# Wide attention: two projections ahead of the scores; narrow attentions: shared constants, early and late keys and values

**Profile.** The page is one execution under the profiler, slowest core; times in us unless marked ns, Lnnn a source line. Parts: engine busy times, 40 slices in busy tenths (PEclk is TensorE's granted clock), DMA queues, the critical chain, the costliest instruction groups (busy, mean ns, idle before and its releaser), DMA issues. The chain is left out here.

```text
span 1998.8 us, 43905 instructions
## 1 busy us (share of the span) xinstructions
PE 1785.8 (89%) x16273; PEld 1146.5 (57%) x16273; DVE 1149.5 (58%) x2464; ACT 831.1 (42%) x2103; POOL 600.6 (30%) x1057
## 2 busy tenths in 40 slices
PE   4899878999999999859976999989999988998697
PEld 3455553677777777656763444445777764554343
DVE  6677666555555556462465555544222255776886
ACT  2455435555555554425441333334333333444232
POOL 3556327222222222200113444410000024553440
PEclk9899969999999999959986999998999987999898
DMA  4000030000000000011010000000000010000001
GB/s 105 2 3 3 34 108 6 6 4 7 6 4 7 7 4 4 1 42 42 1 39 6 2 2 2 2 1 1 1 0 0 0 42 2 3 2 2 0 0 42
DMA packets 47707, 27.16 MB, mean 14 GB/s; under 512 B 10928, under 2 KB 44592, under 8 KB 47536
## 3 DMA queue, kind: packets, MB, share of 16 engines
q1 hardware_dynamic: 42800, 24.64, 4.4%
q10 hardware_dynamic: 4736, 0.15, 0.1%
HBM read 22.69 MB, written 2.10 MB: 12 GB/s over the span
## 5 line engine op out<-in xcount | busy, mean ns | idle before, releaser
L701 DVE TENSOR_REDUCE neg_max<-scores 128x8 f32<-128x1024 f32 x192 | 234.7, 1224 | 143.1 <-PE scores L523 68.9
L1701 POOL TENSOR_TENSOR probs<-probs,inverse 128x512 f32<-128x512 f32 x128 | 133.1, 1039 | 367.0 <-DVE inverse L1901 367.0
L496 PE MATMUL scores<-k_diag,q_all 32*128 32x512 f32 x768 | 225.5, 679 | 6.6 <-DVE neg_max L701 2.8
L638 ACT ACTIVATE probs<-turned 128x1024 f32<-128x1024 f32 x128 | 131.0, 1023 | 224.2 <-PE turned L538 224.2
L510 PE MATMUL turned<-q_diag,k_all 32*128 32x512 f32 x768 | 222.1, 654 | 0.8 <-ACT probs L638 0.7
L1835 ACT ACTIVATE probs<-scores,neg_max 128x128 f32<-128x128 f32 x512 | 181.1, 388 | 4.0 <-DVE neg_max L1893 4.0
L1402 ACT ACTIVATE hidden_f<-hb_f,b_f 128x512 f32<-128x512 f32 x128 | 87.4, 688 | 128.0 <-PE hb_f L1349 127.7
L1826 ACT ACTIVATE heads_t<-heads 128x512 f32<-128x512 f32 x64 | 38.2, 597 | 222.6 <-PE heads L1764 222.6
L1893 DVE TENSOR_REDUCE neg_max<-scores 128x8 f32<-128x1024 f32 x64 | 78.4, 1224 | 85.9 <-PE scores L1748 85.8
L1358 PEld LDWEIGHTS yb_f<-w_f,hidden_f 128*128 128x128 f32 x1024 | 119.2, 192 | 14.8 <-issue 14.6
L1358 PE MATMUL yb_f<-w_f,hidden_f 128*128 128x128 f32 x1024 | 119.3, 275 | 0.0
(11 more groups left out here) (289 smaller groups left out, 3683.9 us busy)
## 6 DMA issues: line engine op xcount, KB each, us to landing
ctx_t<-in_ctx_t_dram SPq DMA_DIRECT2D x24, 256.0 KB, 2.8
w_f<-in_L_ffn_W_dram SPq DMA_DIRECT2D x16, 256.0 KB, 3.1
x_state<-in_x_dram SPq DMA_DIRECT2D x4, 512.0 KB, 7.7
ctx_t<-in_ctx_t_dram SPq DMA_DIRECT2D x16, 128.0 KB, 2.1
out_dram<-x_state SPq DMA_DIRECT2D x4, 512.0 KB, 5.4
w_f<-in_L_ffn_We_dram SPq DMA_DIRECT2D x1, 1024.0 KB, 6.7
taps_f<-in_L_ffn_conv_w_dram SPq DMA_DIRECT2D x1, 768.0 KB, 6.4
w_e_f<-_ffn_expert_weights_dram SPq DMA_DIRECT2D x1, 512.0 KB, 4.4
```

The lines of the kernel that those rows point to most:

```text
L496: last = nc.tensor.matmul(scores[pair][:, (g % 2) * 512:(g % 2 + 1) * 512], cols(q_all, b, S)[quad_rows(g), :], k_diag[quad_rows(g), b % 2 ...
L638: nc.scalar.activation(probs[:, b % 2, pair, :], turned[:, :], ACT.Exp, **bias).then_inc(s["exp_done"], 1)
L701: v.tensor_reduce(neg_max[:, b % 2, 8 * pair:8 * pair + 8], scores[pair][:, :].rearrange("p (h k) -> p h k", k=S), axis=X_AXIS, op=ALU.max ...
L1701: nc.gpsimd.tensor_tensor(p4, p4, inverse[:, n % 2, CH * h:CH * h + CH].unsqueeze(2).to_broadcast([P, CH, S]), ALU.mult).then_inc(s["prob_ ...
```

**Timings so far.**

| what | value |
|---|---|
| time, median of 3 runs | 1998.58 us (1997.14 to 1999.11) |
| profiled execution, its time / its span | 2000.68 / 1998.8 us |
| TensorE matmul busy | 1785.8 us (89%) |
| VectorE / ScalarE / GpSimd busy | 1149.5 / 831.1 / 600.6 us |
| first and last mask matmul of the wide attention (L1743) | 356.2 and 833.9 us |
| copies of a group by ScalarE: turned x (L617) / queries (L623) | 0.60 / 0.69 us |
| first turned x copied, first scores, narrow attentions 1 and 4 | 26.5 and 53.6 us; 1626.1 and 1652.2 us |
| ScalarE after its square root, attention 1 | 1.76 us and 0.45 us of mask loads issued, from 22.73 us on |

**Task.**

```python
x = x + tanh(g_xattn[0]) * attention_16_heads_of_8 (layernorm(x), ctx, key mask)
x = x + tanh(g_ffn[0])   * linear experts, top-k
x = x + tanh(g_xattn[1]) * attention_16_heads_of_64(layernorm(x), ctx, causal)
x = x + tanh(g_ffn[1])   * experts with a capacity
x = x + tanh(g_xattn[2]) * attention_16_heads_of_8 (layernorm(x), ctx, pair mask, only the 27 strongest queries of a head)
x = x + tanh(g_ffn[2])   * gelu experts
x = x + tanh(g_xattn[3]) * attention_16_heads_of_8 (layernorm(x), ctx)
x = x + tanh(g_ffn[3])   * quantised layer with a depthwise convolution
```

**Modification.** In the wide attention every step's first two projections, not one, go ahead of the scores on TensorE, with their copies on ScalarE and VectorE ordered to suit; VectorE does the residual, the statistics and the normalisation ahead of the maximum. In the narrow attentions the constant tiles are made once, in the set-up of the kernel. The keys and values of the first two groups are computed ahead of the queries; the queries' loop then runs alone, with two PSUM buffers for turned x and for queries; the other keys and values follow it, and in the first and fourth attention the last two groups' are placed in the first two steps of the batch pipeline. ScalarE makes the copies of keys and values, VectorE none. The value bias is added by GpSimd where it spreads the values (a plain copy before). The output bias is added to x by GpSimd once in four steps of the pipeline, not in one run before it. The context has four buffers, not two.

```diff
-            nc.gpsimd.memset(st.causal[:, :], 0.0).then_inc(zeroed, 1)
+            nc.gpsimd.memset(st.causal[:, :], 0.0)
+            nc.gpsimd.memset(st.own_rows[:, :, :], 0.0)
+            nc.gpsimd.memset(st.ones_pad[:, :], 0.0).then_inc(zeroed, 1)
             pool.wait_ge(zeroed, 1)
+            nc.gpsimd.memset(st.ones_pad[:, 3 * DK:4 * DK], 1.0)
...
+            own = st.own_rows[:, :, :].rearrange("p b (j g e) -> p b j g e", j=4, g=4)
+            nc.gpsimd.affine_select(out=own, in_=own, compare_op=ALU.not_equal, fill=1.0, base=0,
+                                    pattern=[[-H, 8], [-1, 4], [-4, 4], [0, DK]], channel_multiplier=1)
+            nc.gpsimd.memset(st.v_pad[:, :, :], 0.0)
+            nc.gpsimd.memset(st.spread[:, :, :], 0.0)
+            nc.gpsimd.memset(st.ones_b[:, :], 1.0)
...
+EARLY = 2
...
+    LATE = 0 if select else 2
...
-        k_ps, q_ps, v_ps, xt_ps = scores[0][:, 0:GW], scores[1][:, 0:GW], turned[:, 0:GW], turned[:, GW:2 * GW]
-
-        ctx_in = [sem("ctx_in0"), sem("ctx_in1")]
-        names = ("mask_in consts xn_done xt_done xnt_done k_done k_ready v_done v_ready q_done q_ready bias_added "
+        k_ps, v_ps = turned[:, 0:GW], turned[:, GW:2 * GW]
+        q_ps = [scores[1][:, 0:GW], scores[1][:, GW:2 * GW]]
+        xt_ps = [scores[0][:, 0:GW], heads[1][:, :]]
+
+        ctx_in = [sem(f"ctx_in{i}") for i in range(4)]
...
-                wait(sp, s["v_done"], c - 1)
-                sp.dma_start(ctx_t[:, c % 2, :].rearrange("p (b k) -> p b k", b=GB),
-                             arg["ctx_t"][c * GB:(c + 1) * GB].rearrange("b d k -> d b k")).then_inc(ctx_in[c % 2], 16)
+                wait(sp, s["v_done"], c - 3)
+                sp.dma_start(ctx_t[:, c % 4, :].rearrange("p (b k) -> p b k", b=GB),
+                             arg["ctx_t"][c * GB:(c + 1) * GB].rearrange("b d k -> d b k")).then_inc(ctx_in[c % 4], 16)
...
-            p.memset(v_pad[:, :, :], 0.0)
-            p.memset(spread[:, :, :], 0.0)
-            p.memset(ones_b[:, :], 1.0)
-            p.memset(ones_pad[:, :], 0.0).then_inc(s["consts"], 1)
-            pool.wait_ge(s["consts"], 1)
-            last = p.memset(ones_pad[:, 3 * DK:4 * DK], 1.0)
             if mask == "keys":
-                last = p.tensor_copy(one_row[:, :, :], st.ident32[:, :].unsqueeze(2).to_broadcast([P, NB, S]))
-            if select:
-                p.memset(own_rows[:, :, :], 0.0).then_inc(s["consts"], 1)
-                pool.wait_ge(s["consts"], 2)
-                last = p.affine_select(out=own_rows[:, :, :].rearrange("p b (j g e) -> p b j g e", j=4, g=4),
-                                       in_=own_rows[:, :, :].rearrange("p b (j g e) -> p b j g e", j=4, g=4),
-                                       compare_op=ALU.not_equal, fill=1.0, base=0,
-                                       pattern=[[-H, 8], [-1, 4], [-4, 4], [0, DK]], channel_multiplier=1)
-            last.then_inc(s["consts"], 1)
-
-            pool.wait_ge(s["ready"], 1)
+                p.tensor_copy(one_row[:, :, :], st.ident32[:, :].unsqueeze(2).to_broadcast([P, NB, S])).then_inc(s["consts"], 1)
             if select:
                 pool.wait_ge(topk["norm_done"], NG)
-            for c in range(NG):
+
+            def add_bias(c):
+                pool.wait_ge(s["bias_ready"], 1)
...
-                p.tensor_copy(to, cols(v_all, b, D).rearrange("p (g j e) -> p g j e", g=QUADS, e=DK)) \
-                    .then_inc(s["vpad_ready"], 1)
+                p.tensor_tensor(to, cols(v_all, b, D).rearrange("p (g j e) -> p g j e", g=QUADS, e=DK),
+                                b_v[:, :].rearrange("p (g j e) -> p g j e", g=QUADS, e=DK), ALU.add).then_inc(s["vpad_ready"], 1)
...
+                if b % GB == GB - 1 and b + 1 < NB:
+                    add_bias((b + 1) // GB)
...
-            def keys(c):
-                pe.wait_ge(ctx_in[c % 2], 16 * (c // 2 + 1))
+            def keys_values(c):
+                pe.wait_ge(ctx_in[c % 4], 16 * (c // 4 + 1))
                 wait(pe, s["k_ready"], c)
-                nc.tensor.matmul(k_ps, w_k[:, :], ctx_t[:, c % 2, :], start=True, stop=True).then_inc(s["k_done"], 1)
-
-            def values(c):
+                nc.tensor.matmul(k_ps, w_k[:, :], ctx_t[:, c % 4, :], start=True, stop=True).then_inc(s["k_done"], 1)
                 wait(pe, s["v_ready"], c)
                 for u in range(GB):
-                    last = nc.tensor.matmul(v_ps[:, u * D:(u + 1) * D], ctx_t[:, c % 2, u * S:(u + 1) * S], w_v[:, :],
+                    last = nc.tensor.matmul(v_ps[:, u * D:(u + 1) * D], ctx_t[:, c % 4, u * S:(u + 1) * S], w_v[:, :],
                                             start=True, stop=True)
                 last.then_inc(s["v_done"], 1)
 
             def queries(c):
                 pe.wait_ge(s["xnt_done"], c + 1)
-                wait(pe, s["q_ready"], c)
-                nc.tensor.matmul(q_ps, w_q[:, :], xn_t[:, c % 2, :], start=True, stop=True).then_inc(s["q_done"], 1)
-
+                wait(pe, s["q_ready"], c - 1)
+                nc.tensor.matmul(q_ps[c % 2], w_q[:, :], xn_t[:, c % 2, :], start=True, stop=True).then_inc(s["q_done"], 1)
+
+            for c in range(EARLY):
+                keys_values(c)
             turn_queries(0)
             for c in range(NG):
-                keys(c)
-                values(c)
                 if c + 1 < NG:
                     turn_queries(c + 1)
                 queries(c)
@@ -472,13 +468,14 @@
                     topk["norms"](pe, c - 1)
             if select:
                 topk["norms"](pe, NG - 1)
-            pe.wait_ge(s["k_ready"], NG)
+            for c in range(EARLY, NG - LATE):
+                keys_values(c)
             pe.wait_ge(s["q_ready"], NG)
-            pe.wait_ge(s["v_ready"], NG)
             pe.wait_ge(s["xnt_done"], NG)
             if select:
                 topk["tensor"](pe)
-            pe.wait_ge(s["consts"], 3 if select else 2)
+            if mask == "keys":
...
+                if b == 0 and pair == 0:
+                    pe.wait_ge(s["k_ready"], NG)
+                    pe.wait_ge(s["v_ready"], NG)
...
+                if -2 - LATE < b <= -2:
+                    keys_values(NG + b + 1)
...
-            act.wait_ge(s["ready"], 1)
+            act.wait_ge(loaded, n_loaded)
...
+            def copy_keys_values(c):
+                act.wait_ge(s["k_done"], c + 1)
+                nc.scalar.activation(cols(k_all, c, GW), k_ps, ACT.Identity, bias=b_k[:, 0:1]).then_inc(s["k_ready"], 1)
+                act.wait_ge(s["v_done"], c + 1)
+                nc.scalar.activation(cols(v_all, c, GW), v_ps, ACT.Copy).then_inc(s["v_ready"], 1)
+
+            for c in range(EARLY):
+                copy_keys_values(c)
...
+            for c in range(EARLY, NG):
+                copy_keys_values(c)
...
-            link(v.tensor_scalar(b_o[:, :], b_o[:, :], gate, None, ALU.mult))
...
-            normalise(0)
             for c in range(NG):
-                if c + 1 < NG:
-                    normalise(c + 1)
-                dve.wait_ge(s["k_done"], c + 1)
-                v.tensor_scalar(cols(k_all, c, GW), k_ps, b_k[:, 0:1], None, ALU.add).then_inc(s["k_ready"], 1)
-                dve.wait_ge(s["v_done"], c + 1)
-                v.tensor_tensor(cols(v_all, c, GW).rearrange("p (b d) -> p b d", d=D), v_ps.rearrange("p (b d) -> p b d", d=D),
-                                b_v[:, :].unsqueeze(1).to_broadcast([P, GB, D]), ALU.add).then_inc(s["v_ready"], 1)
+                normalise(c)
+                if c == 0:
+                    v.tensor_scalar(b_o[:, :], b_o[:, :], gate, None, ALU.mult).then_inc(s["bias_ready"], 1)
...
@@ -1789,11 +1796,11 @@
 
             for n in range(-4, NO + 1):
                 todo = fills(n)
-                for f in todo[:1]:
+                for f in todo[:2]:
                     make(f)
                 score(n + 1)
                 contexts(n - 1)
-                for f in todo[1:]:
+                for f in todo[2:]:
                     make(f)
                 project_out(n - 1)
                 turn(n)
@@ -1917,16 +1924,15 @@
                 copy_turned(n - 1, 0)
                 copy_turned(n - 1, 1)
                 invert(n, 1)
-                for f in todo[:1]:
+                for f in todo[:2]:
                     keep(f)
                 if n % 2 == 1 and n >= 3:
                     add_result((n - 3) // 2)
-                maximum(n + 1)
-                if n % 2 == 1 and n >= 3:
                     statistics((n - 3) // 2)
                 if n % 4 == 3:
                     normalise((n + 5) // 4)
-                for f in todo[1:]:
+                maximum(n + 1)
+                for f in todo[2:]:
                     keep(f)
                 invert(n + 1, 0)
 
```

(49 more changed lines are left out.)

**After the run.** The edit saved 2.5% of the run time.

The changed kernel takes 1948.2 us (median of 4 runs, 1947.7 to 1949.83), the kernel before 1997.9 us on the same chips: ratio 0.9747, 95% interval 0.9735 to 0.9759, so 2.5% or about 50 us less. The profiled execution has a span of 1946.2 us and a mean granted clock of 0.946 (0.939 before).

The account below looks back on a forecast made before the run. TensorE sets the pace in the wide attention, busy 313.71 of 330 us. Gains of 20 (wide) + 7 (fourth) + 6 (first) + 13 (third) = 46 us, less about 1 us for GpSimd's bias additions, give 1953 us, range 1943 to 1968.

Parts of the forecast that it names:

- The wide attention: Wide attention: a second projection of about 0.86 us covers most of TensorE's 22.5 us idle ahead of the mask matmul; gain 20 us.
- mis-sized term: Wide attention: TensorE's waits ahead of the mask matmul were counted at their shown time, 62 of 0.36 us each in the mean.
- The chain from scores to turn: Wide attention: this chain keeps room, as a turn uses the probabilities of the step before.
- The strongest case for a slower kernel: Wide attention: scores, maximum, exponents 0.86 us later a step; 64 steps cost about 55 us, total about 2028 us; slower 0.03.
- The first attention: First narrow attention: serial first part gains 6 us, since ScalarE's mask loads hold up its early copies.
- The third attention: Narrow attention with selection: six key and value groups (about 11 us) under VectorE's selection, two under layer norm; norms 13 us earlier.
- The fourth attention: Fourth narrow attention: serial part 19 us in place of 24.4; with a shorter start and fill, gain 7 us.
- the one that hid the first two groups of keys and values under the layer norm at no cost: Fourth attention: of four key and value groups counted as hidden, those that lie under the layer norm.
- the one that placed the last two in the pipeline's start at no cost: Fourth attention: of four key and value groups counted as hidden, those that lie in the fill of the pipeline.
- The old serial part: Fourth attention before the change: 24.4 us, at 3.04 us of TensorE a group (0.43 turn, 0.86 queries, 1.75 keys and values).
- GpSimd's bias in the pipeline: Narrow attentions' pipelines: GpSimd's bias additions inside them cost about 1 us, taken off the summed gain.

**Why the time fell, and where the prediction was right and wrong.**

**The main cause.** The time fell by 50 us, 1997.9 to 1948.2, from two parts that add up to within 3 us: with the wide attention's change alone the kernel took 1971.1 us, 26.7 less, and with the set-up's and the narrow attentions' change alone 1977.8 us, 20.0 less. In the wide attention TensorE is the limit, and the second projection ahead of the scores fills the hole in which it waited for VectorE's copy of the turned probabilities: 62 waits became 3, three of every four steps fell from 7.42 to 7.10 us and the fourth lost a wait shown as 0.82 us, and the stage fell from 507.6 to 477.6 us. In the narrow attentions the serial part ahead of the pipeline became shorter, above all in the one with the selection (324.0 to 303.9 us): its norms are done 13.7 us earlier, as keys and values no longer stand between the queries, and GpSimd no longer holds up VectorE's comparisons (4.12 us became 0.87). Meanwhile the steady batches kept their 5.39, 7.55 and 5.34 us.

**The wide attention: mechanism right, size wrong.** The prediction counted on 20 us, of the 22.5 us of idle time shown ahead of the mask; the stage won 29.9. The mis-sized term is what one wait costs. Where nothing waits, the mask starts 0.86 us behind the start of a projection; with a wait shown as 0.17 us it started 1.20 us behind it. A wait cost its shown time and 0.17 us more, since the projection's last matmul is shown as busy for 0.17 us (1.03 - 0.86) beyond the moment at which the next could start. The starts show this; the ends of matmuls are modelled in the profile. With 59 waits fewer, 19.4 us of shown time and 59 x 0.17 = 10.0 us make 29.4, against 29.9 measured. The kernel in which only three of four steps got the second projection, with VectorE's order as before, confirms it: shown waits 7.9 us less, 45 waits fewer, stage 14.8 us shorter, where shown time alone would give 7.9 and the rule gives 15.6. The Trainium skill, TensorE: Matmul & The Clock Gate, "Single matmul latency", gives a constant of 166 ns beyond the streaming of the columns for a lone matmul at full clock. The same page of the Trainium skill, "Step-by-step: what each phase is for", says that in a stream this drain of one matmul lies under the next. By that rule a wait lays bare what the stream hides, and the trace agrees in size, with 0.17 us.

**The chain from scores to turn kept its room: right.** The strongest case for a slower kernel was that scores 0.86 us later would make that chain the limit. The remaining waits of TensorE in the wide stage are the few that it had (3.5 us for the copied contexts, 1.9 us for the contexts' own input), and its idle time at the mask is 3.1 us.

**The first attention: 6 us forecast, 6.3 measured, in part by luck.** Three traces with this stage's old code gave 227.9, 226.1 and 225.4 us, three with its new code 221.6, 223.1 and 223.3. So the gain is 2.1 to 6.3 us by the pair that is taken, 3.8 in the mean. The prediction took this stage's gain for smaller than the fourth attention's because ScalarE's mask loads hold up its early copies; that was not tested.

**The third attention: 13 us forecast, 20.1 measured.** The old and the new code of this stage differ by 19 to 21 us in every pair of three traces each. The part that was forecast came: the norms are done 13.7 us earlier in the stage (27.8 against 41.5 us), and six groups of keys and values went under VectorE's selection. What the prediction left out is what GpSimd did to VectorE. Before, GpSimd added the output bias to all of x in one run of 9.8 us beside the selection, and four comparisons of VectorE, beside the end of that run and the two multiplications behind it, took 4.12 us; they take 0.87 now. With GpSimd's run put back alone they took 4.12 us again and the stage became 6.5 us longer. VectorE's maxima in the same run kept their 0.87 us. The Trainium skill, SBUF — State Buffer, "Who interferes with whom", says that a VectorE tensor_scalar in a mode of two ports and a GpSimd instruction shut each other out of a shared port pair, while an instruction with one input outside those modes does not contend. By that rule, the trace agrees, in the comparisons (0.28 us each beside an idle GpSimd, 0.91 to 1.30 us beside its instructions) and in the maxima; that the comparisons run in such a mode is not shown. The remaining 3 us lie mostly with the clock. The eight matmuls that rank the queries took 1.16 us, 2.07 before, at half clock. The start of the pipeline, from first scores to first projection, took 32.6 instead of 34.7 us; its first 15 us ran at a mean clock of 0.57 instead of 0.50. TensorE had waited 14.3 us for VectorE's selection before and now works on keys and values up to its end. With GpSimd's run put back it waited 2.7 us there, the eight matmuls took 2.07 us again and the start 35.1 us. The 2.1 us of the start are not certain, though: with the wide attention as before, the same new code took 34.2 us over it.

**The fourth attention: 7 us forecast, 2.9 measured.** Two steps failed: the one that hid the first two groups of keys and values under the layer norm at no cost, and the one that placed the last two in the pipeline's start at no cost. The old serial part was put at 24.4 us (eight groups of 3.04 us are 24.3). The queries' groups took 1.30 us (forecast 1.45), keys and values 1.97 (1.8), and the first scores came 4.5 us earlier. The early groups were worth only 1.9 us of their 3.9 there, by the kernel with all keys and values behind the queries: their context lands 3.1 us behind the stage's start, TensorE starts at half clock, and ScalarE copies them ahead of the first queries, so those came 0.6 us later than before. Then 1.6 us were given back between first scores and first projection (29.9 us instead of 28.3), where the late groups sit. With these two groups put ahead of the first scores the distance was 23.4 us and the stage 2.5 us shorter, with about 10 us less of half clock. In the first attention the same edit cost 2.8 to 4.5 us. So the length of a pipeline's start is set by where the clock drops as much as by the work in it, and what the late place is worth by itself stays open.

**Left out of the sum: the clock elsewhere.** The untouched gelu experts took 281.7 us, 276.8 before: TensorE's clock dropped to half for about 6 us in a stretch in which it counted as busy throughout, and the same 16 matmuls took 10.11 instead of 7.37 us. What TensorE did as the clock fell was a run of 32 matmuls of four columns each, and the kernel before ran the same 32 without a fall. Of the six further kernels that were run, each with parts of the change alone or put back, three had 276.8 to 276.9 us, two 279.6 to 279.7 and one 281.7. One of those without the drop is the changed kernel with nothing but GpSimd's run of the third attention put back, which alters no instruction of the gelu stage and shifts it in time. That speaks for the place in time at which the stage falls, but why the clock falls there was not settled. The Trainium skill, TensorE: Matmul & The Clock Gate, "What's actually happening", describes a clock set by recent activity that is looked at in a rhythm which runs free of the kernel, so that the same work meets it in another phase; by that rule, stages of the same code would differ from kernel to kernel, and the traces agree in that (276.8 to 281.7 us).

**GpSimd's bias in the pipeline: forecast 1 us, measured none.** The distance of projections in the steady batches is the same in both kernels to 0.01 us. What the additions cost in the pipelines' first steps was not isolated.

The total of 1953 us came close to 1948 because 10 us too little in the wide and 7 too little in the third attention stand against 4 too much in the fourth and 5 us of clock that nobody counted. The mechanisms of the wide and the third attention were right; that the errors of size nearly cancelled is luck.

**What to carry to other kernels.**

Where TensorE is the limit, count its waits as well as their time. Here each wait cost 0.17 us more than the profile shows as idle, so 62 waits of 0.36 us were worth half as much again. Before a long serial chain on VectorE is costed, look at what GpSimd runs beside it; here moving 9.8 us of GpSimd's work elsewhere made VectorE's part of the chain 3.3 us shorter. Differences of up to 5 us in stages that were not touched can be the clock alone; a gain of that size in one trace needs a second variant before it is believed.

**What the runs showed of the hardware that was not expected.**

- A matmul's shown duration reaches 0.17 us beyond the point at which the next can start, so a wait of 0.17 us in the profile is a hole of 0.34 us (starts 1.20 instead of 0.86 us apart).
- Four VectorE comparisons of 128x128 took 4.12 us beside GpSimd's additions and multiplications and 0.87 us without them, while maxima and replacements kept their times.
- The granted clock fell to half within a stretch in which TensorE was busy for 100% by the profile (12 us, a mean of 0.67, 0.50 and 0.98 in three stretches of 4 us, in the gelu stage); it fell while TensorE ran matmuls of four columns each. The stretches of the changed kernel:

```profile
1337.10:1341.10 4.00, 4.00 (x20) 2.98 (x20) 1.06 (x4) 1.57 (x3) 0.00 (x0) 0.67 0.02 4
1341.10:1345.10 4.00, 4.00 (x6) 1.69 (x5) 3.55 (x14) 2.79 (x4) 0.00 (x0) 0.50 0.00 0
1345.10:1349.10 4.00, 4.00 (x10) 1.71 (x9) 1.71 (x6) 2.97 (x5) 0.00 (x0) 0.98 0.00 0
```
